# A four-layer graph kernel: the semantic stage with its weights first and its diagonal as a row scale, and a relu taken as a maximum with a constant

## The diff under test

In the semantic stage h1 is transposed on TensorE (step h1T), and ScalarE and VectorE evict its high and low halves from PSUM. The products z0 to z3 now multiply it by the three weight matrices, whose halves are made once (sWH on ScalarE, sWL on GpSimd). The step sem multiplies the results by the upper and lower triangle of the adjacency, for all four graphs of the chain at once: two float32 products of 512 columns. The diagonal part is no matrix product: the diagonal is reduced once (dr) to a column, and a new VectorE step x1d adds diagonal times h1 W0 to x1, 512 columns for a chain.

In gcn, w0 has no bias product. With r the bias term, relu(a + r) = max(a, -r) + r. So y0 is now a maximum with -r (nbrs), on VectorE in place of ScalarE, and the left-out + r goes through Wg1 into the constant that y1 adds (y1c). Two products, brs and brsW, and two VectorE steps make these constants once; brs and brsW use chain 0's bankB, after its z3 has been evicted, and chain 0's w0 waits for y1c.

The table of starts is new for all steps, and the order of the instructions with it (its numbers are left out here). Among others, Wg0H stands earlier on ScalarE.

```diff
...
-        "pe": ["warm1", "warm0", "colsum"],
-        "act": ["fh0", "semH", "Wg0H", "W2H", "W1H"],
+        "pe": ["warm1", "warm0", "colsum", "brs", "brsW"],
+        "act": ["fh0", "sWH", "Wg0H", "W2H", "W1H"],
         "dve": ["half", "warm", "identr", "fst", "fag", "fve", "ebH", "in0", "ebL", "colsum", "rsL", "in1", "a_in",
...
     "front": {
-        "pe": ["outb", "inb", "hT", "in", "gates", "out", "z0", "z1", "z2", "z3", "sem"],
+        "pe": ["outb", "inb", "hT", "in", "gates", "out", "h1T", "z0", "z1", "z2", "z3", "sem"],
         "act": ["h0", "hT", "tanh", "u1", "h1", "h1H", "z0", "z1", "z2", "z3", "h2"],
-        "dve": ["st0", "ag0", "ve0", "gz", "g", "e", "u", "x1", "st1", "ag1", "ve1", "h1L", "x2", "st2", "ag2", "ve2"],
+        "dve": ["st0", "ag0", "ve0", "gz", "g", "e", "u", "x1", "st1", "ag1", "ve1", "h1L", "x1d", "x2", "st2", "ag2", "ve2"],
         "pool": ["rs0", "nb0", "rs1", "nb1", "rs2", "nb2"],
     },
-    "gcn": {"pe": ["q", "w0", "w1", "w2"], "act": ["qH", "y0", "hin"], "dve": ["qL", "y1", "hinL"]},
+    "gcn": {"pe": ["q", "w0", "w1", "w2"], "act": ["qH", "hin"], "dve": ["qL", "y0", "y1", "hinL"]},
...
-        a_sem = sb("a_sem", [3, P])
-        a_semH, a_semL = sb("a_semH", [3, P], F32R), sb("a_semL", [3, P], F32R)
+        a_sem = sb("a_sem", [2, P])
+        diag_m, diag = sb("diag_m", [P]), sb("diag", [1])
+        semWH, semWL = sb("semWH", [3, P], F32R), sb("semWL", [3, P], F32R)
...
+        nbrs, y1c = sb("nbrs", [P]), sb("y1c", [P])
...
+        hw = [t.rearrange("p (k b d) -> p k b d", k=3, b=GB) for t in z_flat]
...
+        brs_bank = bankB[0]
...
-                    g.tensor_tensor(a_sem[:, 0, :], adjT, ident[:, :], ALU.mult).then_inc(done, 1)
+                    g.tensor_tensor(diag_m[:, :], adjT, ident[:, :], ALU.mult).then_inc(done, 1)
                 if step in ("sem0", "sem1"):
-                    k, sign = ((1, 1), (2, -1))[step == "sem1"]
+                    k, sign = ((0, 1), (1, -1))[step == "sem1"]
                     pool.wait_ge(loaded["graph"], 16)
                     g.affine_select(out=a_sem[:, k, :], in_=adjT, compare_op=ALU.is_gt, fill=0.0, base=0,
                                     pattern=[[-sign, P]], channel_multiplier=sign).then_inc(done, 1)
-                if step == "semL":
-                    pool.wait_ge(*after_const("act", "semH"))
-                    g.tensor_tensor(a_semL[:, :, :], a_sem[:, :, :], a_semH[:, :, :], ALU.subtract
-                                    ).then_inc(done, 1)
+                if step == "sWL":
+                    pool.wait_ge(*after_const("act", "sWH"))
+                    g.tensor_tensor(semWL[:, :, :], semW, semWH[:, :, :], ALU.subtract).then_inc(done, 1)
...
+                if step == "dr":
+                    dve.wait_ge(*after_const("pool", "dg"))
+                    v.tensor_reduce(diag[:, :], diag_m[:, :], AX_X, ALU.add).then_inc(done, 1)
...
+                if step == "nbrs":
+                    dve.wait_ge(*after_const("pe", "brs"))
+                    v.tensor_scalar(nbrs[:, :], brs_bank[:, 0:P], -1.0, None, ALU.mult).then_inc(done, 1)
+                if step == "y1c":
+                    dve.wait_ge(loaded["rows_bc"], 16)
+                    dve.wait_ge(*after_const("pe", "brsW"))
+                    v.scalar_tensor_tensor(out=y1c[:, :], in0=brs_bank[:, P:2 * P], scalar=-1.0, in1=rows_bc[:, 2, :],
+                                           op0=ALU.mult, op1=ALU.add).then_inc(done, 1)
...
-                    v.tensor_tensor(flat(hL[c]), flat(h[c]), flat(hH[c]), ALU.subtract).then_inc(done, 1)
+                    v.tensor_tensor(flat(hL[c]), bankB[c][:, :], flat(hH[c]), ALU.subtract).then_inc(done, 1)
+                if step == "x1d":
+                    dve.wait_ge(*after_const("dve", "dr"))
+                    dve.wait_ge(*after("front", "act", c, "z3"))
+                    v.scalar_tensor_tensor(out=flat(x1[c]), in0=ti[c], scalar=diag[:, 0:1], in1=flat(x1[c]),
+                                           op0=ALU.mult, op1=ALU.add).then_inc(done, 1)
...
+                    dve.wait_ge(*after("front", "dve", c, "x1d"))
...
+                if step == "y0":
+
+                    dve.wait_ge(*after_const("dve", "nbrs"))
+                    dve.wait_ge(*after("gcn", "pe", c, "w0"))
+                    v.tensor_tensor(y0[c], as_b(bankB[c]), over_b(nbrs[:, :]), ALU.max).then_inc(done, 1)
                 if step == "y1":
-                    dve.wait_ge(loaded["rows_bc"], 16)
+                    dve.wait_ge(*after_const("dve", "y1c"))
                     dve.wait_ge(*after("gcn", "pe", c, "w1"))
-                    v.tensor_tensor(y1[c], as_b(bankA[c]), over_b(rows_bc[:, 2, :]), ALU.add).then_inc(done, 1)
+                    v.tensor_tensor(y1[c], as_b(bankA[c]), over_b(y1c[:, :]), ALU.add).then_inc(done, 1)
...
-                elif step == "semH":
-                    act.wait_ge(*after_const("pool", "dg", "sem0", "sem1"))
-                    a(a_semH[:, :, :], a_sem[:, :, :], ACT.Copy).then_inc(done, 1)
+                elif step == "sWH":
+                    act.wait_ge(loaded["mats"], 16)
+                    a(semWH[:, :, :], semW, ACT.Copy).then_inc(done, 1)
...
-                    act.wait_ge(*after("front", "act", c, step[:2]))
-                    a(flat(hH[c]), flat(h[c]), ACT.Copy).then_inc(done, 1)
+                    act.wait_ge(*after("front", "pe", c, "h1T"))
+                    a(flat(hH[c]), bankB[c][:, :], ACT.Copy).then_inc(done, 1)
...
-                    a(z[c][:, b, :, :], (bankA, bankB)[b % 2][c][:, 0:3 * P].rearrange("p (k n) -> p k n", k=3), ACT.Copy
+                    a(hw[c][:, :, b, :], (bankA, bankB)[b % 2][c][:, 0:3 * P].rearrange("p (k n) -> p k n", k=3), ACT.Copy
...
-                if step == "y0":
-                    act.wait_ge(*after("gcn", "pe", c, "w0"))
-                    a(flat(y0[c]), bankB[c][:, :], ACT.Relu).then_inc(done, 1)
...
+                if step == "brs":
+                    pe.wait_ge(*after_const("dve", "rsL", "bgL"))
+                    pe.wait_ge(*after("front", "act", 0, "z3"))
+                    mm_(brs_bank[:, 0:P], bg_r[0:96, :], rs_r[0:96, :], start=True, stop=True).then_inc(done, 1)
+                if step == "brsW":
+                    pe.wait_ge(loaded["mats"], 16)
+                    pe.wait_ge(*after_const("dve", "nbrs"))
+                    mm_(brs_bank[:, P:2 * P], nbrs[:, :], Wg1, start=True, stop=True).then_inc(done, 1)
...
+                if step == "h1T":
+                    pe.wait_ge(*after("front", "act", c, "h1"))
+                    transposes(bankB[c], h[c]).then_inc(done, 1)
...
-                    for m, (x_, w) in enumerate(((hH, a_semH), (hH, a_semL), (hL, a_semH))):
+                    if b == 1:
+                        pe.wait_ge(*after("front", "dve", c, "h1L"))
+                    for m, (x_, w) in enumerate(((hH, semWH), (hH, semWL), (hL, semWH))):
...
-                    mm_(as_b(bankA[c]), share_r[:, :], over_b(bias_r[:, :]), start=True, stop=False,
-                        skip_group_check=True)
-                    for b in range(GB):
-                        for k in range(3):
-                            ins = mm_(bankA[c][:, b * P:(b + 1) * P], z[c][:, b, k, :], semW[:, k, :],
-                                      start=False, stop=k == 2, skip_group_check=True)
+                    mm_(as_b(bankA[c]), share_r[:, :], over_b(bias_r[:, :]), start=True, stop=False)
+                    for k in range(2):
+                        ins = mm_(bankA[c][:, :], a_sem[:, k, :], hw[c][:, k + 1, :, :].rearrange("p b d -> p (b d)"),
+                                  start=False, stop=k == 1)
...
-                    pe.wait_ge(*after_const("dve", "rsL", "bgL"))
-                    mm_(as_b(bankB[c]), bg_r[0:96, :], over_b(rs_r[0:96, :]), start=True, stop=False)
+                    if c == 0:
+                        pe.wait_ge(*after_const("dve", "y1c"))
                     pe.wait_ge(*after_const("pool", "Wg0L"))
                     pe.wait_ge(*after("gcn", "act", c, "qH"))
-                    mm_(bankB[c][:, :], Wg0H[:, :], flat(qH[c]), start=False, stop=False)
+                    mm_(bankB[c][:, :], Wg0H[:, :], flat(qH[c]), start=True, stop=False)
...
-                    pe.wait_ge(*after("gcn", "act", c, "y0"))
+                    pe.wait_ge(*after("gcn", "dve", c, "y0"))
```

More of the change, by code:

```diff
@@ L72 @@
     "const": {
-        "pe": ["warm1", "warm0", "colsum"],
-        "act": ["fh0", "semH", "Wg0H", "W2H", "W1H"],
+        "pe": ["warm1", "warm0", "colsum", "brs", "brsW"],
+        "act": ["fh0", "sWH", "Wg0H", "W2H", "W1H"],
         "dve": ["half", "warm", "identr", "fst", "fag", "fve", "ebH", "in0", "ebL", "colsum", "rsL", "in1", "a_in",
-                "out0", "out1", "a_out", "biasH", "biasL", "W3H", "bgH", "bgL", "gb", "gbO", "gbIF", "W4H", "w1",
```

(66 more changed lines are left out.)

## What the kernel has to compute

```python
h = jnp.maximum(_layernorm(x, axis=-1), 0.0)
x = x + _L0_gnn_ref(h, adj, adj, ...)            # gated edge layer
h = jnp.maximum(_layernorm(x, axis=-1), 0.0)
x = x + _L1_gnn_ref(h, L1_gnn_W, adj, L1_gnn_bias)   # the "semantic" stage
h = jnp.maximum(_layernorm(x, axis=-1), 0.0)
x = x + _L2_gnn_ref(h, adj, Wg0, bg0, Wg1, bg1, Wih, Whh, bih, bhh)
h = jnp.maximum(_layernorm(x, axis=-1), 0.0)
x = x + _L3_gnn_ref(h, adj, L3_gnn_W, L3_gnn_a)  # masked attention

# _L1: W is (3, 128, 128)
adj_0 = jnp.diag(jnp.diagonal(adj)); adj_1 = jnp.triu(adj, k=1); adj_2 = jnp.tril(adj, k=-1)
h = jnp.einsum('bjf,kfo->kbjo', x, W)
out = adj_0 @ h[0] + adj_1 @ h[1] + adj_2 @ h[2] + bias

# _L2: two graph layers, then LSTMs over windows of 1, 2, 3 and 4 nodes
h = relu(einsum('ts,bsh->bth', adj, x @ Wg0 + bg0))
h = relu(einsum('ts,bsh->bth', adj, h @ Wg1 + bg1))
```

## Where the time went without the edit

| | |
|---|---|
| time, median of 3 runs | 156.4 us (156.28 to 156.71) |
| time of the profiled execution | 156.96 us |
| its span on the slowest core (core 6) | 155.2 us |
| PE (TensorE matmul) busy | 145.5 us, 94% |
| PEld (TensorE weight load) busy | 123.2 us, 79% |
| DVE (VectorE) busy | 125.2 us, 81% |
| ACT (ScalarE) busy | 119.7 us, 77% |
| POOL (GpSimd) busy | 29.5 us, 19% |
| chain of work that ended last | PE 60%, DVE 15%, ACT 14%, DMA 4% |
| granted TensorE clock, cores 0 to 7 | 0.990 to 1.000 |

### One profiled run, no edit

How to read it: one execution, slowest core, us unless ns; L and a number is a source line. 1 busy time by engine, 2 the same in 40 slices (tenths; PEclk the granted TensorE clock), 3 DMA queues, 4 the chain that set the end, 5 groups by cost and what they waited for, 6 DMA issues and landing times.

```text
span 155.2 us, 2893 instructions; the slowest of 8 cores (153.2 to 155.2 us)
## 1 busy us (share of the span) xinstructions
PE 145.5 (94%) x937; PEld 123.2 (79%) x937; DVE 125.2 (81%) x430; ACT 119.7 (77%) x321; POOL 29.5 (19%) x54
## 2 busy tenths in 40 slices
PE   5996999999999999999999999999999999889990
PEld 2464656969989998898999989878999998677770
DVE  3757999999965268797879898488898899999892
ACT  3273899889996529899996767565979889999970
POOL 2640643033457009000000000000000031413000
PEclk9999999999999999999999999999999999999999
DMA  3858920000000000000000000000000000000216
GB/s 97 221 110 215 282 84 0 0 2 0 6 0 0 0 4 2 0 0 0 0 4 0 0 2 0 4 0 0 2 0 4 0 0 0 4 0 2 68 39 170
DMA packets 7184, 5.13 MB, mean 33 GB/s; under 512 B 768, under 2 KB 6144, under 8 KB 7168
## 3 DMA queue, kind: packets, MB, share of 16 engines
q1 hardware_dynamic: 7168, 4.94, 11.9%
HBM read 3.89 MB, written 1.05 MB: 32 GB/s over the span
## 4 chain that ended last, share of the span: by engine, by line
PE 60%; DVE 15%; ACT 14%; DMA 4%; SPq 3%; issue 1%; DVEq 0%; ACTq 0%
PE bank L1097 14%; PE bank L1091 9%; PE bank L1083 8%; PE bank L1085 8%; ACT h L840 5%; DMA xin<-in_x 4%; PE bank L1050 3%; PE bank L1039 3%; DVE st L563 2%; PE bank L1077 2%; PE bank L1072 2%; PE bank L1058 2%; ACT u L874 2%; SPq L461 2%; PE bank L977 2%; ACT z L901 2%
## 5 line engine op out<-in xcount | busy, mean ns | idle before, releaser
L901 ACT ACTIVATE z<-bank,gb 128x128 f32<-128x128 f32 (+3 forms) x102 | 42.8, 463 | 11.3 <-PE bank L1097 5.7
L1097 PE MATMUL bank<-e,WhhT 128*128 128x128 f32 (+2 forms) x160 | 30.2, 331 | 0.5 <-DVE e L768 0.5
L492 POOL TENSOR_TENSOR rs<-ve,half 128x4 f32<-128x4 f32 (+1 forms) x17 | 17.2, 1014 | 50.6 <-DVE ve L574 50.6
L1097 PEld LDWEIGHTS bank<-e,WhhT 128*128 128x128 f32 x160 | 23.6, 190 | 3.7 <-DVE e L768 0.9
L1083 PE MATMUL bank<-hH,WihH 128*128 128x256 f32 (+2 forms) x72 | 21.8, 321 | 0.0
L1085 PE MATMUL bank<-hH,WihL 128*128 128x256 f32 (+2 forms) x72 | 20.5, 299 | 0.0
L840 ACT ACTIVATE h<-x,nb,rs 128x128 f32<-128x128 f32 x48 | 19.7, 487 | 0.2
L1091 PE MATMUL bank<-hL,WihH 128*128 128x256 f32 (+2 forms) x72 | 17.2, 302 | 0.0
L1083 PEld LDWEIGHTS bank<-hH,WihH 128*128 128x128 f32 x72 | 13.6, 189 | 0.6 <-ACT z L901 0.2
L1085 PEld LDWEIGHTS bank<-hH,WihL 128*128 128x128 f32 x72 | 13.6, 189 | 0.4
L1091 PEld LDWEIGHTS bank<-hL,WihH 128*128 128x128 f32 x72 | 11.6, 188 | 0.7 <-DVE hL L785 0.2
(11 more groups left out here) (141 smaller groups left out, 338.5 us busy)
## 6 DMA issues: line engine op xcount, KB each, us to landing
xin<-in_x SPq DMA_DIRECT2D x8, 128.0 KB, 3.8
WihT<-in_wih_t SPq DMA_DIRECT2D x1, 1024.0 KB, 13.7
out<-xin SPq DMA_DIRECT2D x8, 128.0 KB, 2.0
WhhT<-in_whh_t SPq DMA_DIRECT2D x1, 768.0 KB, 12.6
rows_bc<-in_rows SPq DMA_DIRECT2D x1, 320.0 KB, 9.4
mats<-in_sem_gcn_w SPq DMA_DIRECT2D x1, 320.0 KB, 10.1
graph_t<-in_graph SPq DMA_DIRECT2D x1, 256.0 KB, 3.8
attW<-in_att_w SPq DMA_DIRECT2D x1, 64.0 KB, 10.3
```

The source lines that it names most:

```text
L492: return g.tensor_tensor(rs[c][:, of], ve[c][:, 0, of], half[:, of], ALU.pow)
L901: return a(dst, src, ACT.Tanh, bias=gb[:, p - 1, which:which + 1], scale=(1.0 if which == G else 0.5) * (1.0 if p == 1 else 0.5))
L1097: ins = mm_(dst, weights[:, which * P:(which + 1) * P], x_, start=False, stop=True, skip_group_check=True)
```

## Measured

The kernel now needs 1.3% less time.

The changed kernel took 154.43 us (median of 4 runs, 154.25 to 154.94) against 156.56 us (156.28 to 156.83) of the kernel before. The ratio is 0.9869 with a 95% interval of 0.9839 to 0.9900, which is 2.05 us of 156.4. The profiled execution took 154.94 us; its span on the slowest core (core 2) is 153.2 us, and the median span of the eight cores went from 153.95 to 152.3 us.

A forecast was written before the change was run, and what follows sets the result against it. TensorE was taken to bound the kernel from about 39 to about 134 us: its net of about -1.75 us, less 0.4 us lost in the front, gave -1.3 us, so 156.4 - 1.3 = 155.1 us, range 153.9 to 156.5.

The forecast's parts named there:

- The price of the wide products: Semantic stage's second half: two float32 products of 512 columns at 1.84 us replace 2.68 us, saving 0.84 us a chain.
- Four transposes: Last chain, on TensorE: the added transposes cost up to 0.6 us, set against the savings.
- the two constant products: On TensorE: the products that make the constants cost some 0.3 us, set against the savings.
- its sum for the stretch in which TensorE is always busy: From about 39 to about 134 us: TensorE's net is about -1.75 us, which should reach the end.
- The front gives 0.4 us back: Before the saturated stretch: added VectorE passes and a transpose, partly absorbed by TensorE's savings, lose 0.4 us.
- The relu part: w0 in all four chains: bias product gone, 0.95 us saved; y0 moves 0.7 us per chain into VectorE's slack.
- a danger: Front: x1d and h1's longer way delay 2.5 us, or chain 0's w0 stalls TensorE; ends at 157.2 us; slower 0.11.

## Looking back

### Why the prediction was right, and where its terms were off

The prediction was 155.1 us, 1.3 us less than before, in a range of 153.9 to 156.5; measured were 154.4 us, or 2.05 us less by the ratio. The direction was right and the time in the range; the gain was half as much again as forecast. That the time came so near is in part luck: in the profiled executions the front cost 0.9 us more than the prediction had, and the rest of the kernel gave 1.2 us more.

**The main cause.** TensorE is busy nearly all the time from about 40 to 120 us, and the change takes work off it there. From the start of the third chain's step sem, before which both kernels have done the same steps (but for the new transposes and constant products), to the end it took 114.4 us before and 111.2 us after (medians of the eight cores), 3.2 us less. The new arithmetic is 2.4 us of that: with the old arithmetic in the new order this stretch took 113.6 us. What the products add to the chain of waits says the same. In the second half of the semantic stage 12 float32 products of 128 columns, 2.68 us for a chain, became two of 512 columns, 1.72 us, and two chains have this step there. With the four bias products of 0.24 us and one chain's transposes the sum is 2 x 0.96 + 4 x 0.24 - 0.46 = 2.4 us. Of the other 0.8 us, 0.3 us is a lower granted clock on one die in the profiled execution before (0.97 or 0.98 from 60 to 110 us), and 0.5 us came with the new order.

**The price of the wide products: sized too high.** Two float32 products of 512 columns were put at 1.84 us from four float32r passes of 0.23 us; they took 1.72. Four transposes were put at up to 0.6 us, from a mean that holds pauses; on the chain they took 0.46. With the measured prices, and the 0.3 us that the prediction took off for the two constant products, its sum for the stretch in which TensorE is always busy is 2.1 us, and not 1.75. The Trainium skill, Perfetto Trace Analysis, Matmuls, says that larger matmuls are more efficient than smaller ones. The trace agrees, but little of the gain is that: eight products of 128 columns at 2.68 / 12 us would take 1.79 us, against 1.72 for the two wide ones, so 0.89 of the 0.96 us comes from the third of the products that became a row scale.

**The front gives 0.4 us back: this step failed.** The prediction took 0.4 us as lost ahead of the stretch in which TensorE is always busy, since VectorE, with its added passes, is full there. TensorE came to the third chain's sem 1.6 us later than before (41.05 against 39.5 us), and only 0.3 us of that is the constant products, which the prediction had counted elsewhere. The loss came with the order of the instructions, and not with the new arithmetic: with the old arithmetic in the new order TensorE came there 3.1 us later than before (42.6 us), and the new arithmetic brings 1.5 us back.

Nor does VectorE alone bound the front. TensorE was 7.84 us of 8 busy there before, VectorE 7.75, and what is put on either reaches the end in part. 1.72 us of products put back into the first two chains cost 1.1 to 1.5 us; without the four added VectorE passes, 3.5 us of its time, the kernel took 153.88 us, 0.5 us less (0.9 us by the ratio).

**The relu part, put at 0.95 - 0.3 = 0.65 us.** In the new order it gave about 0.4 us twice over (159.27 to 158.81 us with the old semantic stage, ratio 0.9897 to 0.9869 with the new one). Both differences lie inside their intervals. From the third chain's sem to the end it gave nothing with the old semantic stage (113.6 us with it and without it) and 0.65 us with the new one (111.9 to 111.2 us), where 0.95 us of products are gone. Whether the rest is lost on VectorE, which now has the relu, stays open.

**What the prediction didn't see: the order.** It took the new order as given. The order alone, with the old arithmetic, took 159.27 us, 1.4% over the kernel before; the new arithmetic in the old order, its new steps put in by hand, 162.31 us, 3.3% over it. The two only pay together. With the old arithmetic ScalarE's evictions leave TensorE idle for 0.63 to 0.69 us in each of three chains, and the next chain's transposes fill that gap. Without other work between the transposes and the products that use their halves, these make a gap of their own, 0.73 us in one chain. The prediction named a danger, that a longer way from h1 to its halves delays the front by 2.5 us and the kernel ends slower. The front was delayed by 1.6 us in the changed kernel, mostly by the order, and by 4.3 us with the new steps in the old order.

The order also helped where no step is new: from one and the same product of the last windows (117.2 us before, 116.25 us after) to the end it took 36.7 us before and 36.0 us after. With the old arithmetic in the new order it was 36.2 us, with the new arithmetic in the old order 36.5 us. No run changed the order of this part alone, so what it is worth by itself is not shown.

### What to carry to other kernels

Where two engines are both over 95% busy in a stretch, don't ask which of them bounds it: price what is taken off and put on each, and count both in part. When the order of the instructions changes too, look for points that the busiest engine reaches with the same work done in both kernels, and compare the times there: a sum of terms can meet the measured total while single terms are far off. A saving is worth what the order of the instructions lets it be: a new step with a round trip to another engine needs other work behind it, and the time to look for it is with the step, not after. Price a matmul by what it adds to the chain of waits, not by the mean of its records.

### What the hardware showed that was not expected

The pass x1d reads two operands of 512 float32 columns from SBUF. In three chains it took 0.74 us, in the fourth 1.28 us, and on all eight cores it was so within 0.02 us; then, and only then, GpSimd was in a long row of subtractions on SBUF. In the kernel after (VectorE's instructions, then GpSimd's of the same time):

```profile
42.98 0.74 DVE L709 SCALAR_TENSOR_TENSOR x<-z,diag,x 128x512 f32<-128x512 f32 x1
53.48 1.28 DVE L709 SCALAR_TENSOR_TENSOR x<-z,diag,x 128x512 f32<-128x512 f32 x1
54.69 0.68 DVE L747 TENSOR_TENSOR hL<-bank,hH 128x512 fp32r<-128x512 f32 x1
```

```profile
50.21 5.71 POOL L548 TENSOR_TENSOR WihL<-WihT,WihH 128x512 fp32r<-128x512 f32 x4
```

The VectorE instruction behind it, under the same GpSimd work, has one operand in PSUM and took its usual 0.68 us. The Trainium skill, SBUF — State Buffer, Who interferes with whom, says that a VectorE instruction with two SBUF inputs contends with a GpSimd instruction that reads SBUF, and one with at most one such input outside the two-port modes doesn't. The trace agrees: 1.28 us with two operands in SBUF, 0.68 us with one in PSUM. It fell where VectorE has slack (6.47 us of 8 busy from 48 to 56 us), and no run here took GpSimd's work away, so that it is the cause is not shown by an experiment.
